# Grouped-query attention: queries of all batches projected ahead of the batch loop, kept in DRAM, rotated in the weighing phase

## The diff under test

Ahead of the loop the layer norm of all 512 rows is computed in four tiles of 128 rows, and each query head is projected for all eight batches at once (512 columns). The heads are moved from PSUM into two stages of four heads, by ScalarE (even) and VectorE (odd), and stored to DRAM; batch 0's part is copied to `q_raw`. The transposed rows, the keys' tail, also go through DRAM. In the loop, `q_raw` of the next batch is loaded, squared, summed, rotated and multiplied during the weighing phase, into `q_next` and `q_sb`. In the border three key units of the next batch stand where the two query units stood.

```diff
-    UNITS = Q_UNITS + KV * len(COLS)
-    GROUPS = Q_UNITS + len(COLS)
+    UNITS = KV * len(COLS)
+    GROUPS = len(COLS)
+    AHEAD = 3
+    HEADS_PER_STAGE = 4
-    VALUES_BY_UNIT = {1: 0, 5: 1, 9: 2, 17: 3}
+    VALUES_BY_UNIT = {2: 0, 5: 1, 9: 2, 15: 3}
-    ANGLE_AFTER = {2: 1, 4: 2, 5: 3, 7: 4, 10: 5, 12: 6}
+    ANGLE_AFTER = {2: 1, 4: 2, 5: 3, 8: 4, 10: 5, 12: 6}
+    QUERY_AFTER = {3: 0, 7: 1}
...
 # sync: DMA
+                def load_queries(b):
+                    sp.dma_start(q_raw[:, :, :], q_rows[b].rearrange("p (u k) -> p u k", u=Q_UNITS)).then_inc(q_loaded.sem, 16)
...
+                for k in range(STAGES):
+                    last = (k + 1) * HEADS_PER_STAGE // 2
+                    sp.wait_ge(even_moved.sem, even_moved.at(0, last))
+                    sp.wait_ge(odd_moved.sem, odd_moved.at(0, last))
+                    sp.dma_start(q_rows[:, :, k * HEADS_PER_STAGE * SEQ:(k + 1) * HEADS_PER_STAGE * SEQ].rearrange("b p k -> p b k"),
+                                 stage[:, k % 2, :, :]).then_inc(q_stored[k % 2].sem, 16)
...
 # GpSimd, at the end of a batch
+                    for u in range(Q_UNITS):
+                        query_add(b + 1, u)
+                    g.wait_ge(score_done.sem, score_done.at(b, 2 * len(KEYS)))
+                    g.sem_inc(paused.sem, 1)
+                    for u in range(Q_UNITS):
+                        query_multiply(b + 1, u)
...
 # ScalarE, in the weighing
-                        if j == 4:
-                            N.scalar(a, b + 1)
+                        if j == 1:
+                            a.wait_ge(q_loaded.sem, q_loaded.at(b))
+                            a.wait_ge(ss_done.sem, ss_done.at(b, GROUPS))
+                            a.sem_inc(paused.sem, 1)
+                            for u in range(Q_UNITS):
+                                query_squares(b + 1, u)
+                        if j in (4, 7):
+                            query_power(b + 1, (4, 7).index(j))
+                    for u in range(AHEAD - 1):
+                        squares(b + 1, u)
                     for m in range(2):
                         a.wait_ge(attn_turned.sem, attn_turned.at(b, m + 1))
...
-                    for u in range(Q_UNITS):
-                        squares(b + 1, u)
+                    squares(b + 1, AHEAD - 1)
...
 # TensorE, ahead of the loop
-                N.tensor(pe, 0, K.ident)
-                pe.wait_ge(N.xnT_done.sem, N.xnT_done.at(0))
-                unit(0, 0)
-                unit(0, 1)
...
+                for head in range(H):
+                    if head >= 4:
+                        moved(head - 4)
+                    for m in range(CH):
+                        mm = pe.matmul(head_bank(head), wq[:, m, head * D:(head + 1) * D], xnT_all[:, m, :],
+                                       start=(m == 0), stop=(m == CH - 1))
+                    mm.then_inc(head_done.sem, 1)
+                for u in range(AHEAD):
+                    moved(H - 4 + u)
+                    unit(0, u)
+                moved(H - 1)
+                for u in range(Q_UNITS):
+                    query_sums(0, u)
...
 # TensorE, weighing and border
-                        if j == 7:
+                        if j == 2:
                             pe.wait_ge(v_copied.sem, v_copied.at(b, len(KEYS)))
-                            N.tensor(pe, b + 1, K.ident)
-
-                    pe.wait_ge(N.xnT_done.sem, N.xnT_done.at(b + 1))
-                    unit(b + 1, 0)
+                            query_sums(b + 1, 0)
+                        if j == 5:
+                            query_sums(b + 1, 1)
+
+                    for u in range(AHEAD - 1):
+                        unit(b + 1, u)
                     pe.wait_ge(attn_done.sem, attn_done.at(b))
...
-                    unit(b + 1, 1)
+                    unit(b + 1, AHEAD - 1)
...
 # VectorE, ahead of the loop
+                v.wait_ge(q_copied.sem, q_copied.at(0, STAGES))
                 for u in range(Q_UNITS):
+                    rotate_queries(0, u)
+                v.wait_ge(tails_stored.sem, tails_stored.at(0, CH))
+                for u in range(AHEAD - 1):
                     rotate(0, u)
...
 # VectorE, in the weighing
-                        if j == 3:
-                            N.statistics(v, b + 1)
-                        if j == 6:
-                            N.normalise(v, b + 1)
-                        if j == 9:
-                            tail_rows(b + 1)
+                        if j in QUERY_AFTER:
+                            if j == min(QUERY_AFTER):
+                                v.wait_ge(q_loaded.sem, q_loaded.at(b))
+                                v.wait_ge(q_rope_done.sem, q_rope_done.at(b, Q_UNITS))
+                            rotate_queries(b + 1, QUERY_AFTER[j])
```

More of the change, by code:

```diff
@@ L1054, in context_gqa @@
         k_low = S.sb("k_low", [P, KV, ALL], BF16)
+        q_raw = S.sb("q_raw", [P, Q_UNITS, WIDE])
+        q_next = S.sb("q_next", [P, H, SEQ])
         q_sb = S.sb("q", [P, H, SEQ])
@@ L1080, in value_bank @@
             return pv_ps[:, j % 2, :]
-        N = Norm(S, SEQ, misc_ps[:, 0:CH * SEQ].rearrange("p (c k) -> p c k", c=CH))
+        rows_of = k_sb[:, :, :].rearrange("p g k -> p (g k)")
+        ROWS = TILES * DIM
+        x_all = rows_of[:, 0:ROWS].rearrange("p (t d) -> p t d", t=TILES)
+        xn_all = rows_of[:, ROWS:2 * ROWS].rearrange("p (t d) -> p t d", t=TILES)
+        xnT_all = rows_of[:, 2 * ROWS:3 * ROWS].rearrange("p (c k) -> p c k", c=CH)
+        stage = work.rearrange("p (s b k) -> p s b k", s=2, b=BATCH)
+        q_rows = nc.dram_tensor("gqa_q_rows", [BATCH, P, H * SEQ], F32, kind="Internal").ap()
+        tails = nc.dram_tensor("gqa_tails", [BATCH, P, CH, SEQ], F32, kind="Internal").ap()
+        ln_stats = S.sb("ln_stats", [P, TILES, 6])
+        ln_mean_var = S.sb("ln_mean_var", [P, TILES, 2])
+        ln_log = S.sb("ln_log", [P, TILES])
+        ln_rstd = S.sb("ln_rstd", [P, TILES])
+        ln_eps = S.sb("ln_eps", [P, 1])
+        ln_eps_set = S.sig("ln_eps_set")
+        x_loaded = [S.dma(f"x_loaded_{i}") for i in range(2)]
+        stats_done = S.sig("stats_done", per=TILES)
+        mean_var_done = S.sig("mean_var_done", per=TILES)
+        ln_log_done = S.sig("ln_log_done")
+        ln_rstd_done = S.sig("ln_rstd_done")
+        xn_done = S.sig("xn_done", per=TILES)
+        turned = S.sig("turned", per=TILES)
+        xnT_done = [S.sig(f"xnT_done_{c}") for c in range(CH)]
+        head_done = S.sig("head_done", per=H)
+        even_moved = S.sig("even_moved", per=H // 2)
+        odd_moved = S.sig("odd_moved", per=H // 2)
+        q_copied = S.sig("q_copied", per=STAGES)
+        q_stored = [S.dma(f"q_stored_{i}", per=STAGES // 2) for i in range(2)]
+        tails_stored = S.dma("tails_stored", per=CH)
+        tail_loaded = S.dma("tail_loaded")
+        q_loaded = S.dma("q_loaded")
+        q_square_done = S.sig("q_square_done", per=Q_UNITS)
+        q_ss_done = S.sig("q_ss_done", per=Q_UNITS)
+        q_log_done = S.sig("q_log_done", per=Q_UNITS)
+        q_root_done = S.sig("q_root_done", per=Q_UNITS)
+        q_by_cos_done = S.sig("q_by_cos_done", per=Q_UNITS)
+        q_by_sin_done = S.sig("q_by_sin_done", per=Q_UNITS)
+        q_summed = S.sig("q_summed", per=Q_UNITS)
+        q_rope_done = S.sig("q_rope_done", per=Q_UNITS)
+        q_low_done = S.sig("q_low_done", per=Q_UNITS)
         LOADS = 3
@@ L1156, in reciprocal_root, with stage_of, head_bank @@
         def reciprocal_root(u):
[L1157 to L1160, removed]
+            return rstd_k[:, u // KV % 2, u % KV, :]
+        def stage_of(head):
+            return stage[:, head // HEADS_PER_STAGE % 2, :, head % HEADS_PER_STAGE * SEQ:(head % HEADS_PER_STAGE + 1) * SEQ]
+        def head_bank(head):
+            return big_ps[:, head % 4, :]
         with nc.Block() as block:
@@ L1226, in _, with query_add, query_multiply @@
                 g.memset(neg_peak[:, :], 0.0).then_inc(ones_set.sem, 1)
+                def query_add(t, u):
+                    view, table, heads = query_views(u)
+                    g.wait_ge(q_by_cos_done.sem, q_by_cos_done.at(t, u + 1))
+                    g.wait_ge(q_by_sin_done.sem, q_by_sin_done.at(t, u + 1))
+                    g.tensor_tensor(q_next[:, heads, :], q_next[:, heads, :], view(by_sin[:, u, :]), ALU.add).then_inc(q_summed.sem, 1)
+                def query_multiply(t, u):
+                    view, table, heads = query_views(u)
+                    g.wait_ge(q_summed.sem, q_summed.at(t, u + 1))
+                    g.wait_ge(q_root_done.sem, q_root_done.at(t, u + 1))
+                    g.tensor_tensor(q_sb[:, heads, :], q_next[:, heads, :], view(rstd_q[:, u, :]), ALU.mult).then_inc(q_rope_done.sem, 1)
+                for u in range(Q_UNITS):
+                    query_add(0, u)
+                for u in range(Q_UNITS):
+                    query_multiply(0, u)
                 with g.Fori(0, BATCH) as b:
```

(118 more changed lines are left out.)

220 lines of the change are left out of this document (118 added, 102 removed).

## What the kernel has to compute

```python
kv_in = concat([context_hidden, draft_hidden], axis=1)      # 1665 rows; draft_hidden = layernorm(x)
q = rms_norm((draft_hidden @ Wq.T).reshape(b, 64, 16, 128), q_norm_w)
k = rms_norm((kv_in @ Wk.T).reshape(b, 1665, 4, 128), k_norm_w)
v = (kv_in @ Wv.T).reshape(b, 1665, 4, 128)
q, k = rope(q, draft_position_ids), rope(k, full_position_ids)
probs = softmax(q @ k.T * SCALE)                            # 4 query heads share a key head
x = x + (probs @ v) @ Wo.T
```

## Where the time went without the edit

| | us |
|---|---|
| median of 3 runs (lowest, highest) | 2100.24 (2096.96, 2111.49) |
| the profiled execution's own time | 2100.95 |
| its span | 2099.2 |
| busy: TensorE matmul, VectorE, ScalarE, GpSimd | 1795.8, 1273.5, 899.5, 558.9 |

### One profiled run, no edit

How to read it: one execution, slowest core, us unless ns; L and a number is a source line. 1 busy time by engine, 2 the same in 40 slices (tenths; PEclk the granted TensorE clock), 3 DMA queues, 4 the chain that set the end, 5 groups by cost and what they waited for, 6 DMA issues and landing times. The chain is left out here.

```text
span 2099.2 us, 38176 instructions
## 1 busy us (share of the span) xinstructions
PE 1795.8 (86%) x13990; PEld 1204.4 (57%) x13998; DVE 1273.5 (61%) x2463; ACT 899.5 (43%) x1485; POOL 558.9 (27%) x555
## 2 busy tenths in 40 slices
PE   5788787888666877699999999999999999999457
PEld 2455554555435664438567485683855838658244
DVE  6466446555525764586665856648567486574574
ACT  5455653566334432263352633526335263352223
POOL 5033312331213340060421504206033060330110
PEclk9999998999877998699999998989989899898678
DMA  4775377455830003120110101102011020110200
GB/s 133 161 192 131 96 163 184 113 131 129 211 121 15 9 16 144 58 66 32 53 64 20 65 31 57 59 20 65 31 53 64 5 80 31 44 40 0 68 16 26
DMA packets 91561, 157.53 MB, mean 75 GB/s; under 512 B 12185, under 2 KB 82744, under 8 KB 90683
## 3 DMA queue, kind: packets, MB, share of 16 engines
q1 hardware_dynamic: 58074, 103.16, 15.1%
q10 hardware_dynamic: 33376, 52.79, 11.6%
HBM read 132.88 MB, written 23.05 MB: 74 GB/s over the span
## 5 line engine op out<-in xcount | busy, mean ns | idle before, releaser
L1606 DVE TENSOR_TENSOR gqa_work<-gqa_big_ps,gqa_work 128x512 f32<-128x512 f32 x224 | 152.4, 689 | 135.0 <-PE gqa_big_ps L1466 118.8
L1479 PEld LDWEIGHTS gqa_pv_ps<-gqa_v,gqa_work 128*128 128x128 f32 (+1 forms) x1792 | 215.1, 191 | 9.0 <-issue 3.5
L1479 PE MATMUL gqa_pv_ps<-gqa_v,gqa_work 128*128 128x129 f32 (+1 forms) x1792 | 218.0, 275 | 0.0
L1365 ACT ACTIVATE gqa_work<-gqa_work 128x1024 f32<-128x1024 f32 x112 | 118.4, 1057 | 227.3 <-DVE gqa_work L1606 227.3
L1466 PE MATMUL gqa_big_ps<-gqa_q,gqa_k 128*128 128x256 f32 (+1 forms) x896 | 213.0, 381 | 0.0
L1402 PE MATMUL gqa_big_ps<-gqa_weights_ctxT,gated_weights_wqk 128*128 128x416 f32 (+1 forms) x512 | 199.3, 529 | 11.2 <-DVE gqa_by_sin L1578 11.2
L1430 PE MATMUL gqa_pv_ps<-gated_weights_wv,gqa_weights_ctxT 128*128 128x512 f32 x416 | 198.5, 600 | 6.1 <-ACT gqa_v L1296 6.1
L1578 DVE SCALAR_TENSOR_TENSOR gqa_by_sin<-gqa_big_ps,gqa_norm_w,gqa_sin 64x416 f32<-64x416 f32 (+2 forms) x292 | 193.5, 663 | 6.8
L1466 PEld LDWEIGHTS gqa_big_ps<-gqa_q,gqa_k 128*128 128x128 f32 (+1 forms) x896 | 155.2, 183 | 32.1 <-DVE gqa_work L1606 6.9
L1232 POOL TENSOR_TENSOR gqa_q<-gqa_q,gqa_by_sin 128x512 f32<-128x512 f32 x16 | 20.3, 1269 | 575.0 <-DVE gqa_by_sin L1578 575.0
L1589 DVE TENSOR_REDUCE gqa_peaks<-gqa_big_ps 128x1 f32<-128x416 f32 (+1 forms) x256 | 134.1, 583 | 43.3 <-PE gqa_big_ps L1452 43.3
(11 more groups left out here) (424 smaller groups left out, 3244.3 us busy)
## 6 DMA issues: line engine op xcount, KB each, us to landing
cross_k_stack<-cross_k_spread ACTq DMA_DIRECT2D x32, 672.0 KB, 13.6
gqa_work<-gqa_rstd_rows SPq DMA_DIRECT2D x24, 832.0 KB, 4.9
cross_k_stack<-cross_k_spread ACTq DMA_DIRECT2D x32, 528.8 KB, 9.8
gqa_weights_ctxT<-in_ctxT SPq DMA_DIRECT2D x7, 1601.0 KB, 6.5
cross_k_spread<-cross_k_parts SPq DMA_DIRECT2D x24, 448.0 KB, 6.5
cross_k_spread<-cross_k_parts SPq DMA_DIRECT2D x24, 352.5 KB, 2.7
gqa_pos<-in_pos SPq DMA_DIRECT2D x10, 800.5 KB, 4.2
gqa_work<-gqa_rstd_rows SPq DMA_DIRECT2D x8, 834.0 KB, 4.2
```

The costliest lines, as they stand in the source:

```text
L1365: a.activation(now, now, ACT.Exp).then_inc(prob_done.sem, 1)
L1479: mm = pe.matmul(pv_ps[:, i // 3, i % 3 * 129:i % 3 * 129 + 129], prob[0:n, j % SLOTS, i, :], v_sb[0:n, j, i // 2, :], start=(j == 0 and i ...
L1606: v.tensor_tensor(prob[0:n, j % SLOTS, 4 * half:4 * half + 4, :].rearrange("p i k -> p (i k)"), big_ps[0:n, 2 * (j % 2) + half, :], peak_r ...
```

## Expected

The prediction took TensorE to bound the whole batch. Its terms, -52 - 2.5 + 2 + 18 = -34.5 us, plus 4 us of stall, gave 2070 us, range 2042 to 2096 us; over 1% faster had a chance of 0.68.

## Measured

The kernel now needs 4.3% less time.

The changed kernel takes 2011.21 us (median of 4 runs, 2007.39 to 2014.72) against 2098.6 us of the kernel before beside it (4 runs): a ratio of 0.957, 95% interval 0.954 to 0.961. That is 87 us less; 30 us less were forecast.

What follows compares the result with a forecast made beforehand.

Steps and rivals of the forecast that it cites:

- The query projection, 7.5 us, leaves each of seven borders: 52 us: Borders between batches: 7.5 us of TensorE query projection leaves each of seven, key units due anyway replace it; 52 us less.
- A border of the kernel before takes what the rows of one border show: Border behind the weighing: query projection halves of 3.79 and 3.68 us, read from one border's rows, priced as 7.5 us each.
- The two sums of query squares only move into the weighing and bring nothing: Two sums, about 1.1 us each, move from border into the weighing phase, where TensorE is the bound too; no gain.
- 18 us more ahead of the loop, 2 us for a further pair of sums: Ahead of the loop: first key rotation about 18 us later, behind 16 projected heads; batch 0 gets one more pair, 2 us.
- The border behind the last batch, 2.5 us less: Behind the last batch: three useless key units, some 5 us, replace 7.5 us of query projection; 2.5 us less.
- 0.5 us of stall a batch in the weighing, or 9 us on the slow side: Weighing: query rotation adds 0.5 us stall per batch, 4 us; slow case 9 us in each of eight, about 2138 us.
- Nothing outside the layer: Code ahead of and behind the layer: the prediction's sum holds no term for it.

## Review

### Why the prediction was wrong

The forecast was 30 us faster, the measurement is 87 us faster, and the predicted range, 2042 to 2096 us, ended above it. The main cause of what was missed is TensorE's granted clock in the borders of the kernel before. A border is the stretch behind a batch's weighing in which the attention is turned and projected to the output; in six of its eight borders TensorE ran 13.5 us at half clock. With only the query products of that kernel made wide, these stretches were gone and seven batches took 40.3 us less. What the prediction counted came out about as counted.

- *The query projection, 7.5 us, leaves each of seven borders: 52 us.* Right as work. TensorE's busy time at or close to full clock fell from 122.3 to 115.0 us a batch, 7.4 us, and with the 64-column query products put back into the border of the changed kernel seven batches took 49 us longer.
- *A border of the kernel before takes what the rows of one border show.* This is the step that failed: the sum took 7.5 us of query products from a single border and put the clock at nothing. That border was one of only two at full clock. In the other six the same instructions took 19.3 us instead of 12.8, at a mean granted clock of 0.65: 13.5 us at half clock, 6.5 us lost, 39 us in all. The page had shown it: the group of the query products has 99.7 us of busy time, while 13.9 us ahead of the loop and eight borders of 7.5 us make 74. Against the kernel before with wide query products, at full clock in every border, the changed kernel is some 38 us faster (0.957 against 0.975 of the time of the kernel before), near the 30 us forecast.
- *Why the clock held afterwards* was shown by taking the kernel before and making only its query products 512 columns wide at equal TensorE time: every border was then at full clock, seven batches took 40.3 us less, and the kernel 2050.3 us (ratio 0.975). With key units of 417 columns among them the narrow products did no harm either: put back into the changed kernel they cost 7.0 us a border and no long stretch at half clock. With one key unit in the border instead of three they brought stretches of 7 to 10 us back in seven of eight borders, and the kernel went from 0.981 to 0.994 of the time of the kernel before. The same time in wide products, again with one key unit, had at most 3.4 us and took 19.0 us less in seven batches. So two parts of the change each act on the clock: the narrow products go, the wide ones of the key units come. What it is in the wide products that holds it, their width or their fewer weight loads, was not separated, and the first two borders of the kernel before, at full clock with the narrow products, show that the shape does not decide alone. After the change three borders in seven batches have a short dip, some 1.4 us each.
- *The Trainium skill*, in "TensorE: Matmul & The Clock Gate", section "HAM oscillation — how this bites in real kernels", puts the loss at half of the time spent at the lower level. This trace agrees: half of 13.5 us is 6.8, and 6.5 were measured. The same section explains the fall by idle gaps of TensorE. The run with one key unit and no query products, where TensorE waited 2.6 us and the clock fell in every border, may be such a case; the border before is not, since its records show TensorE busy for 19.30 of 19.30 us. The measurement decides: records without a gap did not keep the clock up.
- *The two sums of query squares only move into the weighing and bring nothing.* Right for the work, but the change also shortens waits, which the sum left out: TensorE's idle time fell from 4.3 to 2.1 us in a batch without a dip, 15 us in seven. In these batches the wait of key units for VectorE's rotation (7.6 us) is gone, and that of values for their copy fell from 6.1 to 2.3 us. The lead of three key units is not what removes the first: with one unit in the border it was gone as well. The second stood at 0.8 us with one unit alone and at 5.4 and 5.5 us with one unit and the query products put back. What removes either was not tried alone.
- *18 us more ahead of the loop, 2 us for a further pair of sums.* Close: the first result came 17.1 us later after the layer's start, with one border, 3.0 us shorter, already in it. *The border behind the last batch, 2.5 us less*, fits too: a border at full clock fell from 12.79 to 9.78 us.
- *0.5 us of stall a batch in the weighing, or 9 us on the slow side.* No stall is to be seen. From the end of the peaks to the reciprocal the weighing took 54.49 us instead of 53.23, 1.26 us more with two sums of about 1 us in it, and VectorE's wait for scores hardly changed (118.8 to 116.8 us): the rotation fills gaps.
- *Nothing outside the layer.* The span shows 9.1 us less ahead of it and 2.4 us more behind, in code that the change does not touch. In the profiled executions of the six experiments the layer starts between 848.8 and 853.7 us, in that of the kernel before at 860.4; one of the six, at 849.0, is the kernel before with only its query products made wide. So the 9.1 us do not look like this change's doing; where they come from stays open.

Added up for the seven batches: 52 us of work, 15 us of waits, and 39 us of clock less 4 us for the dips that remain make the 102 us between the first and the eighth result; 17 us go back ahead of the loop. With the 9.1 us ahead of the layer and the 2.4 us behind it the profiled executions differ by 91.9 us, the medians by 87.

### What to carry to other kernels

Before a stretch is priced from one timeline, compare it with its repetitions: the same instructions with another duration point to the granted clock, which the same view prints, and the group's total on the page against one instance times its count shows at once that something differs. Where a serial border between phases holds only products of few columns, put independent wide products of the next phase there: here two more key units gave TensorE work while it would wait and kept all but a short dip of the clock, 36 us in seven batches. Changing what stands in such a border can therefore be worth more than the time of the work, and how much more is to be measured by putting single parts back.

### What was unexpected of the hardware

- TensorE's clock fell to 0.50 for 13.5 us in a border in which its records leave no gap (19.30 of 19.30 us busy): behind 48 products of 129 columns, with 64 of 64 columns, 8 transposes and 32 of 256 columns; with 16 products of 512 columns for the 64 (records of the trace in all counts) it stayed at 1.00 in every border.
- It did not fall in the first two borders of the kernel before, with the same instructions, and then fell in every one of the next six, the batches all 133.1 us long.
- While GpSimd's first query addition ran, ahead of the loop, VectorE's two sine products of a query unit, which read SBUF alone, took 2.40 us instead of 1.51, and the addition itself 1.76 instead of 1.27 us. It stands at this one place, in the trace of the changed kernel and of the five runs built on it. The next addition lay beside a key rotation that reads PSUM, and neither was slowed (1.32 and 1.27 us).
